# Graph attention layer on one core: the second adjacency block and the output weights are loaded behind the first tile's store, and x_low moves ahead of the scores in odd tiles

### What does this kernel compute?

```python
# N = 4096, D_IN = 1024, H = 16, DH = 64
seq = (x @ W_seq).reshape(N, H, DH)
score1 = jnp.einsum('nhd,d->hn', seq, a1)
score2 = jnp.einsum('nhd,d->hn', seq, a2)
scores = jax.nn.leaky_relu(score1[:, :, None] + score2[:, None, :], 0.2)
scores = scores + (1.0 - adj)[None, :, :] * MASK_VAL
attn = jax.nn.softmax(scores, axis=-1)
hidden = jnp.einsum('hij,jhd->ihd', attn, seq).reshape(N, D_IN)
y = jax.nn.elu(hidden @ W_out + b_out)
return _layernorm(x + y)
```

### Which lines change?

GpSimd issues the even part of adjacency block 1, and behind it the first part of `W_out`, only once both halves of tile 0 of `seq` have been stored. (`seq_stored[n]` starts at one DMA's worth, so two mean that tile 0 is stored.) And in odd tiles VectorE makes the low part of the next x tile before the first half's scores, where it made it between the two halves; even tiles keep the old order.

```diff
@@ gpsimd: the first loads
             pool.dma_start(adj_in[:, 0, :], adj_t[0, 0, :, :]).then_inc(adj_loaded[0], DMA)
             pool.dma_start(adj_odd[:, :], adj_t[0, 1, :, :]).then_inc(s.odd_loaded, DMA)
             pool.wait_ge(w_loaded[KT - 1], DMA)
+            for n in range(2):
+                pool.wait_ge(seq_stored[n], 2 * DMA)
             pool.dma_start(adj_in[:, 1, :], adj_t[1, 0, :, :]).then_inc(adj_loaded[1], DMA)
 
             for k in range(KT):
@@ vector: project_tile
                     fix_adj(0)
                 elif t % 2 == 1 and t > 1:
                     fix_adj(t // 2)
+                if t % 2 == 1 and t < NT - 1:
+                    x_low(t + 1, 0)
                 scores(t, 0)
-                if 0 < t < NT - 1:
-                    x_low(t + 1, (t + 1) % 2)
+                if t % 2 == 0 and 0 < t:
+                    x_low(t + 1, 1)
                 scores(t, 1)
```

### What did one profiled run look like?

The page is one execution under the profiler, slowest core; times in us unless marked ns, Lnnn a source line. Parts: engine busy times, 40 slices in busy tenths (PEclk is TensorE's granted clock), DMA queues, the critical chain, the costliest instruction groups (busy, mean ns, idle before and its releaser), DMA issues.

```text
span 2644.1 us, 85939 instructions
## 1 busy us (share of the span) xinstructions
PE 2591.2 (98%) x36620; PEld 2222.1 (84%) x36620; DVE 2344.5 (89%) x3432; ACT 2082.1 (79%) x1999; POOL 144.8 (5%) x150
## 2 busy tenths in 40 slices
PE   7999997999999999999999999999999999999998
PEld 3555555999999999999999999999999999944443
DVE  6777767999999999999999999999999998766666
ACT  5556567999999999999999999999999999622222
POOL 2441004000000000000000000000000000000000
PEclk9999998999999999999999999999999999999999
DMA  7876762121111112111111111121111111455554
GB/s 234 225 201 178 186 155 74 33 45 32 37 40 37 33 37 45 32 37 34 44 33 37 42 35 34 35 45 33 37 37 41 33 32 37 115 144 154 155 148 130
DMA packets 319517, 204.58 MB, mean 77 GB/s; under 512 B 280848, under 2 KB 281360, under 8 KB 315280
## 3 DMA queue, kind: packets, MB, share of 16 engines
q1 hardware_dynamic: 298512, 127.21, 20.5%
q0 software_dynamic: 7040, 41.95, 7.3%
q10 hardware_dynamic: 13824, 33.56, 3.3%
HBM read 164.13 MB, written 55.31 MB: 83 GB/s over the span
## 4 chain that ended last, share of the span: by engine, by line
PE 76%; issue 15%; DMA 4%; POOL 2%; DVE 2%; ACT 1%; ACTq 0%; POOLq 0%; SPq 0%
PE ps L992 70%; DMA adj_in<-in_adj 4%; PE ps L911 2%; PE ps L913 2%; PE ps L912 2%; DMA seq_d<-seq_o 1%; ACT adj_in L452 1%; PE ps L901 0%; POOL rstd L433 0%; PE ps L929 0%; DVE prod L616 0%; ACT seq_o L469 0%; POOL rhs L417 0%; POOL vbuf L410 0%; POOL adj_odd L357 0%
## 5 line engine op out<-in xcount | busy, mean ns | idle before, releaser
L521 ACT ACTIVATE state<-s1row,s 128x1024 int8<-128x1024 f32 x1536 | 1617.4, 1137 | 45.2 <-PE ps L992 44.9
L992 PE MATMUL ps<-rhs,state 128*128 128x130 f16 x16384 | 1220.9, 220 | 16.8 <-DVE neg L729 12.7
L992 PE MATMUL ps<-rhs,neg 128*128 128x130 f16 x16384 | 1222.2, 220 | 0.0
L992 PEld LDWEIGHTS ps<-rhs,state 128*128 128x128 fp8e4 x16384 | 1004.6, 97 | 17.4 <-issue 17.2
L992 PEld LDWEIGHTS ps<-rhs,neg 128*128 128x128 fp8e4 x16384 | 1004.4, 97 | 0.0
L721 DVE SCALAR_TENSOR_TENSOR state<-state,adjT 128x1024 uint32<-128x1024 uint32 x512 | 627.1, 1225 | 20.7 <-ACT state L521 13.2
L710 DVE TENSOR_SCALAR state<-s1row,s 128x1024 uint8<-128x1024 f32 x512 | 385.0, 752 | 0.3 <-DVE rhs L683 0.3
L729 DVE TENSOR_SCALAR neg<-state 128x2048 uint16<-128x2048 uint16 x512 | 352.8, 689 | 9.0 <-DVE state L721 0.5
L911 PE MATMUL ps<-w_hi,xT_hi 128*128 128x512 f16 x496 | 189.1, 381 | 16.4 <-DVE xT_lo L606 16.3
L546 ACT ACTIVATE ev<-ps 128x1040 f32<-128x1040 f32 x128 | 132.9, 1038 | 85.9 <-PE ps L992 85.9
L912 PE MATMUL ps<-o_w,hT_hi 128*128 128x512 f16 x512 | 194.0, 379 | 0.0
(11 more groups left out here) (102 smaller groups left out, 1770.3 us busy)
## 6 DMA issues: line engine op xcount, KB each, us to landing
s1row<-s_d SPq DMA_DIRECT2D x63, 512.0 KB, 4.3
xin<-in_x SPq DMA_DIRECT2D x32, 512.0 KB, 5.1
adj_in<-in_adj POOLq DMA_DIRECT2D x16, 1024.0 KB, 14.3
adj_odd<-in_adj POOLq DMA_DIRECT2D x16, 1024.0 KB, 9.8
seq_d<-seq_o ACTq DMA_DIRECT2D x64, 256.0 KB, 4.7
hid_d<-vbuf SPq DMA_DIRECT2D x128, 128.0 KB, 2.6
xres<-in_x SPq DMA_DIRECT2D x32, 512.0 KB, 5.1
out<-ybuf ACTq DMA_DIRECT2D x32, 512.0 KB, 5.0
```

Of the source, the lines that this page charges most:

```text
L521: nc.scalar.activation(state[:, slot, jj, :].bitcast(I8), s1row[:, slot_row, :], ACT.Sign, scale=-1.0, bias=ns2[:, head, j:j + 1]).then_in ...
L992: return nc.tensor.matmul(ps[:, k, br * V2:(br + 1) * V2], m[:, sl, jj, k * P:(k + 1) * P].bitcast(F8), rhs[:, par, j, br, :], start=start ...
```

### What were the times without the change?

| what | value |
|---|---|
| median of 3 runs | 2649.26 us (2648.19 to 2652.07) |
| the profiled execution: time, span | 2646.28 us, 2644.1 us |
| PE busy over the span | 2591.2 us (98%) |
| DVE busy over the span | 2344.5 us (89%) |
| ACT busy over the span | 2082.1 us (79%) |
| granted TensorE clock, mean | 0.994 |

### What happened to the run time?

The edit hardly moved the run time (-0.41%).

| | median | lowest to highest | executions |
|---|---|---|---|
| before | 2649.45 us | 2648.19 to 2652.99 | 6 |
| changed | 2638.63 us | 2636.01 to 2642.26 | 6 |

The ratio is 0.9959 with a 95% interval of 0.9947 to 0.9971: 10.8 us by the medians, 8 to 14 us by the interval. The kernel became faster by 0.4%. The two profiled executions lie closer together, 2646.28 and 2638.67 us, a difference of 7.6 us: the profiled execution of before was faster than all six of the table.

What follows compares the result with a forecast made beforehand. TensorE was taken to set the first stage's pace except where it waits for the low part of x. 5.3 + 5, about 10 us off, with attention and output stages unchanged, gave 2639.5 us, range 2633 to 2646 us.

Steps and rivals of the forecast that it cites:

- Step 1: First stage's start: moving two loads (1.57 MB) behind tile 0's store moves the copy from 39.95 to 34.6, 5.3 us off.
- Step 2: Later first stage: of near 9 us TensorE idle time, scores behind the low part give 4 to 6 us back.
- Step 3: Odd tiles, first stage: scores behind the low part give each episode of lag some 3.6 us of slack.
- my 4 us of scores: Later first stage: after the repair, 4 us of scores (51.41 to 55.39) hold back the low part in odd tiles.
- The other side: First stage: moved load collides with tile 1's stores (15 us), tile 3 some 6 us later, 2655 us; slower 0.04.

### Why was the prediction right in its time, and which of its steps were off?

The forecast was 2639.5 us, from 5.3 us at the start and about 5 later; 2638.6 was measured. That the sum came so close is luck in part: it left out what the granted clock does behind a wait, and what is lost at the end of the stage, and the profiled pair shows 7.6 us of the 10.8.

**The main cause, measured.** The change is faster by two parts that each pay alone. With the held loads alone the kernel took 2646.4 us (ratio 0.9986, 0.9977 to 0.9995), with the low part ahead of the scores in odd tiles alone 2645.3 us (0.9977, 0.9968 to 0.9986), with both 2638.6 us (0.9959, 0.9947 to 0.9971). By the ratios that is 3.7, 6.1 and 10.9 us. By the medians both together give more than the two alone, 10.8 against 3.2 + 4.3; the intervals don't separate that from a plain sum. The held loads pay through an earlier store of tile 0 and so an earlier tile 3; the early low part pays through shorter waits of TensorE later in the stage (8.6 us in the trace before, 5.8 with it alone).

**Step 1: without the two loads ahead of it, tile 0's store lands before TensorE needs its buffer, and 5.3 us come off the path to tile 3.** Right as far as tile 3's start. I estimated the landing at about 33 us, from 1.57 MB at the queue's 4.3 us per MB; GpSimd, which waits for it, was released at 34.0, and ScalarE copied tile 1's second half at 34.89 instead of 39.95 us. Tile 3 started at 50.99 instead of 56.66 us. It is this wait that counts, not the traffic as such: with tile 0 in a buffer of its own and every load where it was, tile 3 started at 51.59 us, and the kernel took 2647.1 us, 0.6 above the time with the held loads alone (ratio to before 0.9991, 0.9982 to 1.0001: alone, this isn't clear of no gain). By the page "DMA: Bandwidth & Descriptors" of the Trainium skill, section "Issuing engines are not separate DMA queues", transfers started by ScalarE, SyncE and GpSimd run on the same 16 DMA engines and interleave; the trace agrees, since a 256 KB store on ScalarE's queue took 15.3 us behind GpSimd's loads and under 10 us with two of them held.

What the forecast left out is the clock behind a wait. In every trace TensorE stood idle ahead of tile 2, of tile 3 or of both (5.58 and 2.09 us in the kernel before), and behind at least one of these waits the granted clock fell to its lower level for some six to ten matmuls, which then came 0.43 instead of 0.22 us apart. In tile 2 that is hidden, since tile 3 waits anyway; in tile 3 it isn't. So with the loads held, the transposes of x tile 4, in the middle of tile 3, came 5.7 us (the changed kernel), 2.7 (the held loads alone) and 2.8 us (with the even parts loaded first) earlier than before, although tile 3 started 5.7, 4.3 and 4.5 us earlier.

**Step 2: later, x_low ahead of the scores takes back 4 to 6 of some 9 us of idle time.** The direction was right, and in the profiled pair the size was off: TensorE's idle time from 75 to 400 us fell from 8.7 to 5.3 us, by 3.4. What I had priced too low is the loop behind it, the chain of adjacency loads: the odd part is loaded, the even part behind it lands 14.3 us after its issue, ScalarE packs both (3.6 us each, plus what lies between), and only then is the next pair issued. It also takes from what is won. TensorE ran 9.3 us ahead of the kernel before at the stage's last transposes and 6.1 us ahead when the attention stage began, since the last block landed late and VectorE's last scores behind it. My sum had no term for the end of the stage. With the start alone brought forward, the idle time after 75 us was 10.95 us in one trace, but the executions of that kernel differ by 11.0 us among themselves, so whether the hold alone gives something back there isn't shown.

What is left after the change is that chain. Its 13 rounds from the issue at 58.03 us to the one at 381.10 take 24.85 us each. With the even part issued first, and the odd part behind it, it landed 9.4 us after its issue, TensorE's idle time from 75 to 400 us went from 5.3 us to none, the round took 24.25 us (61.54 to 376.80), TensorE's own pace for two tiles, and the kernel 2632.5 us. In that kernel, without lag, the parts can be priced one by one: without the hold it took 2637.5 us, 5.0 more (6.1 by the ratios), near the 5.3 of the forecast; with the low part in its old place 2636.7 us, 4.2 more (5.8 by the ratios).

**Step 3: x_low's place pays by slack against late blocks.** That is only part of it. With the blocks on time the old place still cost TensorE four waits of 0.75 us, all in rounds in which GpSimd splits the output weights: there a score product of VectorE took 1.95 us instead of 0.69, ahead of the low part. And my 4 us of scores (51.41 to 55.39) were read in tile 2, an even tile, whose order the change leaves, and one product there was stretched to 1.18 us; in an odd tile later in the same trace the scores ahead of the low part take 3.5 us (389.08 to 392.57).

**The other side.** The held load was to collide with tile 1's stores and bring tile 3 some 6 us late. It did not: ScalarE had no wait for a store of tile 1, and tile 3 started earlier.

**What stays open.** The medians differ by 10.8 us and the two profiled executions by 7.6; 6.1 of these are in the first stage and 1.5 behind it, which no experiment explains. The profiled executions with one part alone took 2647.97 and 2646.34 us, no less than the 2646.28 of before, so the price of each part alone rests on the medians. Before the change single executions ran from 2644.89 to 2655.25 us (27 of them in one session). The three kernels with the even part first each stayed within 2.8 us, and one of them within 0.53, over 5 executions; the kernel with the early low part alone stayed within 3.4 us over 11. That fits a spread that comes from how late each block's loads land and how much slack the low part has, but no trace shows a slow and a fast execution of one kernel side by side, so it isn't shown.

### What carries over to other kernels?

When a wait for a single buffer's store ends late, look at what else is in the DMA engines at that time, and hold back what isn't needed yet. But an earlier start is only kept if the next limit has room (here 9.3 us became 6.1 at the stage's end): look for the loop behind it (here load, pack, next load) and compare its round with the pace of the bounding engine. Count what the clock costs behind a wait, too. And in such a loop, issue first the transfer that is needed first: that one swap was worth 6 us on top of the 11 of this change.

### What did the runs show of the hardware?

VectorE's product of two SBUF operands (128x512, fp32) takes 0.69 us alone and up to 2.51 us beside GpSimd's arithmetic; in all eight traces every such product of the first stage that took over 0.75 us overlapped one of GpSimd's arithmetic instructions. In the run with the even part first and x_low late, VectorE's product and GpSimd's subtraction on two operands were on the timelines at the same time:

```profile
89.65 2.51 DVE L618 TENSOR_TENSOR prod<-seq_o,a_row 128x512 f32<-128x512 f32 x1
...
89.49 2.13 POOL L384 TENSOR_TENSOR adjT<-adjT 128x1024 f16<-128x1024 f32 x1
```

GpSimd's instruction ended at 91.62 us and VectorE's 0.54 us later, at 92.16: nearly its whole length alone, after the other's end. The page "SBUF — State Buffer" of the Trainium skill, section "🔬 SBUF: two separate sides", says that the port pair which the two engines share is held for a whole instruction, also against a VectorE operation with two SBUF inputs, and that the other engine fully blocks. This pair of rows agrees with it. The pair shown with the experiment doesn't: there the product began first, at 85.15 us, took 1.95 us all the same, and ended at 87.10, 1.20 us before GpSimd's one-operand scaling, begun at 85.47, ended at 88.30. What released it isn't shown.
